# Attention and mixture-of-experts block: slot embeddings in the first steps, first scores between projections, expert weight loads after the moves

## The diff under test

Slot embeddings: their load goes to GpSimd's queue at the start, statistics to the end of step -3, normalisation and transposes to the end of step -1. The gain and bias, times `scale`, are applied as per-partition operands in ScalarE's copies out of PSUM after the transpose, in place of two GpSimd operations on the whole tensor. The load of `x` for blocks 4 to 15 is issued in the first group of loads. The norm's gain and bias are loaded at step 2. Score rounds of the fill stand in slots 0 to 7 of step -1 in place of 11 to 18. In the expert phase each move is cut in two (halves of the batch rows) with a semaphore for each half, the combining rounds wait for their own half, and the next pair's `Wg` and `Wu` loads wait for the moves of the previous half. The value bias's copy goes from VectorE to ScalarE.

```diff
 AT_FILL = {
-    "rows": (11, 12, 13, 14, 15, 16, 17, 18), "maxT": 19, "max_parts": 19,
+    "rows": (0, 1, 2, 3, 4, 5, 6, 7), "maxT": 8, "max_parts": 8,
...
         load_ctx(2, 2)
+        sp.dma_start(x_all[:, 4:B], x[4:B].rearrange("b n d -> n b d")).then_inc(x_in[1], 16)
...
-        def later_inputs():
-
-            sp.dma_start(x_all[:, 4:B], x[4:B].rearrange("b n d -> n b d")).then_inc(x_in[1], 16)
-            sp.dma_start(slot[:], a["slot_embeds"].rearrange("(j two) s d -> (two s) j d", two=2)).then_inc(slot_in, 16)
-            for t, n, rows in ((slot_g, "slot_g", P), (slot_b, "slot_b", P), (scale, "scale", P), (keep["norm_g"], "norm_g", N), (keep["norm_b"], "norm_b", N)):
-                sp.dma_start(t[:], a[n].partition_broadcast(rows)).then_inc(slot_in, 16)
...
-            if t == -2:
-                later_inputs()
             store_keys(b, t)
...
+            if t == 2:
+                for n in ("norm_g", "norm_b"):
+                    sp.dma_start(keep[n][:], a[n].partition_broadcast(N)).then_inc(norm_in, 16)
...
         for i in range(NBUF):
             pool.memset(qt[i][:].bitcast(F32), 0.0).then_inc(qt_zero, 1)
+        pool.dma_start(slot[:], a["slot_embeds"].rearrange("(j two) s d -> (two s) j d", two=2)).then_inc(slot_in, 16)
...
                 pool.wait_ge(x_in[1], 16)
                 residual(4 * t + 4, 4 * t + 8)
 
-            gain, bias = (v[:].rearrange("p (o d) -> p o d", o=1).broadcast_to([P, SC, D]) for v in (slot_g, slot_b))
-            if t == B - 3:
-                pool.wait_ge(slot_norm, SC)
-                pool.wait_ge(slot_gain, 2)
-                nc.gpsimd.tensor_tensor(slot[:], slot[:], gain, ALU.mult).then_inc(slot_scaled, 1)
-            if t == B - 2:
-                pool.wait_ge(slot_scaled, 1)
-                nc.gpsimd.tensor_tensor(slot[:], slot[:], bias, ALU.add).then_inc(slot_ready, 1)
...
         def slot_embeddings():
 
-            dve.wait_ge(slot_in, 16 * 6)
-            nc.vector.tensor_scalar(slot_g[:], slot_g[:], scale[:], None, ALU.mult).then_inc(slot_gain, 1)
-            nc.vector.tensor_scalar(slot_b[:], slot_b[:], scale[:], None, ALU.mult).then_inc(slot_gain, 1)
+            dve.wait_ge(slot_in, 16)
             for j in range(SC):
                 nc.vector.bn_stats(slot_st[:, j, :], slot[:, j, :]).then_inc(slot_stats, 1)
             for j in range(SC):
...
         def slot_normalised():
 
+            dve.wait_ge(gains_in, 48)
+            nc.vector.tensor_scalar(slot_sb[:], slot_gb[:], scale[:], None, ALU.mult).then_inc(slot_gain, 1)
             dve.wait_ge(slot_means, SC)
             dve.wait_ge(slot_rstd, 1)
...
             if t == -3:
                 probability_pads()
-                value_bias()
+                slot_embeddings()
+            if t == -2:
+                bias_through_output()
             if t == -1:
-                bias_through_output()
-            if t == B - 4:
-                slot_embeddings()
-            if t == B - 3:
                 slot_normalised()
+            if t == B - 1:
+                dve.wait_ge(norm_in, 32)
...
+        with nc.allow_non_contiguous_dma(reason="two small vectors, one value per partition"):
+            act.dma_start(slot_gb[:, 0, :], a["slot_g"].rearrange("(c p) -> p c", p=P)).then_inc(gains_in, 16)
+            act.dma_start(slot_gb[:, 1, :], a["slot_b"].rearrange("(c p) -> p c", p=P)).then_inc(gains_in, 16)
+        act.dma_start(scale[:], a["scale"].partition_broadcast(P)).then_inc(gains_in, 16)
...
-            if t == B - 1:
+            if t == -3:
+                act.wait_ge(vec_in, 32)
+                nc.scalar.activation(bv_bc[:], bv_col[:].rearrange("p (c o) -> p c o", o=1).broadcast_to([P, 2, N]), ACT.Copy).then_inc(bvb_ready, 1)
+            if t == -1:
+                act.wait_ge(slot_gain, 1)
                 for g in range(SC // 2):
                     act.wait_ge(seT_done, g + 1)
-                    nc.scalar.activation(seT[:, :, 2 * g * P:(2 * g + 2) * P], rows_ps[:, g % 2, :].rearrange("p (c s) -> p c s", c=2),
-                                         ACT.Copy).then_inc(seT_ready, 1)
+                    for c in range(2):
+                        nc.scalar.activation(seT[:, c, 2 * g * P:(2 * g + 2) * P], out_ps[g % 2][:, 2 * c * P:(2 * c + 2) * P], ACT.Identity,
+                                             scale=slot_sb[:, 0, c:c + 1], bias=slot_sb[:, 1, c:c + 1]).then_inc(seT_ready, 1)
...
-                        pe.wait_ge(bov_ready, 1)
+                        pe.wait_ge(seT_ready, SC)
...
                 part(s, b, t, trip)
-            if t == -2:
+            if t == -3:
                 pe.wait_ge(w_in["o"], 16)
                 pe.wait_ge(bvb_ready, 1)
                 for kc in range(2):
                     mm = nc.tensor.matmul(bvo_ps, bv_bc[:, kc, :], w["o"][:, kc, :], start=(kc == 0), stop=(kc == 1))
                 mm.then_inc(bvo_done, 1)
-            if t == B - 1:
-                pe.wait_ge(slot_ready, 1)
-                pe.wait_ge(max_lo, B)
+            if t == -1:
+                pe.wait_ge(bov_ready, 1)
                 for g in range(SC // 2):
+                    pe.wait_ge(slot_norm, 2 * g + 2)
                     if g >= 2:
-                        pe.wait_ge(seT_ready, g - 1)
+                        pe.wait_ge(seT_ready, 2 * (g - 1))
                     for c in range(2):
                         for j in range(2):
-                            mm = nc.tensor.transpose(rows_ps[:, g % 2, (2 * c + j) * P:(2 * c + j + 1) * P], slot[:, 2 * g + j, c * P:(c + 1) * P], ident[:])
+                            mm = nc.tensor.transpose(out_ps[g % 2][:, (2 * c + j) * P:(2 * c + j + 1) * P], slot[:, 2 * g + j, c * P:(c + 1) * P], ident[:])
                     mm.then_inc(seT_done, 1)
...
                     u = 4 * pair + 2 * h + e
-                    sp.wait_ge(eo_ready, 2 * u + 2)
-                    sp.sem_inc(waited, 1)
-                    if not first:
-                        sp.wait_ge(comb_done, 4 * (2 * pair + h - 1))
                     dst = eo_pair[h][e * SL:(e + 1) * SL].rearrange("s (t two) d -> s t two d", two=2)
-                    for odd in range(2):
-                        sp.dma_start(dst[:, :, odd, :], eo[e][odd * SL:(odd + 1) * SL]).then_inc(eo_moved[h][e], 16)
+                    for g in range(2):
+                        sp.wait_ge(eo_ready, 2 * u + g + 1)
+                        sp.sem_inc(waited, 1)
+                        if not first and g == 0:
+                            sp.wait_ge(comb_done, 4 * (2 * pair + h - 1))
+                        for odd in range(2):
+                            sp.dma_start(dst[:, 2 * g:2 * g + 2, odd, :], eo[e][odd * SL:(odd + 1) * SL, 2 * g:2 * g + 2]).then_inc(eo_moved[h][e][g], 16)
...
                     pool.wait_ge(wl_ready[e], pair + 1)
+                    if not first:
+                        pool.wait_ge(eo_moved[1][e][1], 32 * pair)
                     pool.sem_inc(waited, 1)
                     load_gate_up(pool, a, keep, e, pair + 1)
...
                         if not (first and h == 0):
-                            dve.wait_ge(eo_moved[1 - h][e], 32 * pair + 32 * h)
+                            dve.wait_ge(eo_moved[1 - h][e][g], 32 * pair + 32 * h)
...
                         if c % 2 == 1 and prev:
+                            if r % 2 == 0:
+                                for x in range(2):
+                                    pe.wait_ge(eo_moved[1 - h][x][r // 2], 32 * pair + 32 * h)
                             if r == 0:
-                                for x in range(2):
-                                    pe.wait_ge(eo_moved[1 - h][x], 32 * pair + 32 * h)
                                 pe.wait_ge(comb_in, 16 * pair + 16 * h)
...
             if last:
-                for x in range(2):
-                    pe.wait_ge(eo_moved[1][x], 32 * pair + 32)
                 for r in range(4):
+                    if r % 2 == 0:
+                        for x in range(2):
+                            pe.wait_ge(eo_moved[1][x][r // 2], 32 * pair + 32)
                     pe.wait_ge(acc_ready, 4 * (2 * pair + 1) + r - 1)
                     combine(2 * pair + 1, 1, r)
```

More of the change, by code:

```diff
@@ L171, in attention_phase @@
     slot, seT = sb("slot", [P, SC, D], F32), keep["seT"]
-    slot_g, slot_b, scale = sb("slot_g", [P, D], F32), sb("slot_b", [P, D], F32), sb("scale", [P, 1], F32)
+    slot_gb, slot_sb, scale = sb("slot_gb", [P, 2, 2], F32), sb("slot_sb", [P, 2, 2], F32), sb("scale", [P, 1], F32)
     slot_st, slot_mv, slot_rs = sb("slot_st", [P, SC, 6], F32), sb("slot_mv", [P, SC, 2], F32), sb("slot_rs", [P, SC], F32)
     slot_ve = sb("slot_ve", [P, SC], F32)
-    slot_in, slot_gain, slot_stats, slot_means, slot_var, slot_rstd, slot_norm, slot_scaled, slot_ready, seT_done, seT_ready = (
+    slot_in, slot_gain, slot_stats, slot_means, slot_var, slot_rstd, slot_norm, seT_done, seT_ready, norm_in = (
```

(17 more changed lines are left out.)

## The program it belongs to

```python
def layernorm(x, g=1, b=0): ...            # over the last axis, eps 1e-5

# x (16,100,256), ctx (16,361,256); 16 heads of 16
x = x + attention(layernorm(x), ctx, ctx, mask)           # Wq, Wk, Wv, Wo with biases
h = layernorm(layernorm(x), norm_g, norm_b)               # (16,100,256)
se = layernorm(slot_embeds, slot_g, slot_b) * scale       # 16 experts x 64 slots x 256
logits = einsum('bnd,esd->bnes', h, se)
dispatch = softmax(logits, axis=1)                        # over the 100 tokens
combine = softmax(logits over all 1024 slots)
slots = einsum('bnd,bnes->besd', h, dispatch)
gate = gelu(slots @ Wg[e] + bg[e]);  up = slots @ Wu[e] + bu[e]     # 256 -> 512
eout = (gate * up) @ Wd[e] + bd[e]                        # 512 -> 256
out = x + einsum('bns,bso->bno', combine, eout)
```

## The kernel as it stood

| | us |
|---|---|
| median of three runs (lowest to highest) | 1232.62 (1227.69 to 1235.58) |
| profiled execution, its own time | 1230.74 |
| its span in the profile | 1229.0 |
| TensorE busy (PE) | 1094.6 (89%) |
| VectorE busy (DVE) | 701.0 (57%) |
| ScalarE busy (ACT) | 576.1 (47%) |
| GpSimd busy (POOL) | 344.7 (28%) |

### Profiler output for the unedited kernel

How to read it: one execution, slowest core, us unless ns; L and a number is a source line. 1 busy time by engine, 2 the same in 40 slices (tenths; PEclk the granted TensorE clock), 3 DMA queues, 4 the chain that set the end, 5 groups by cost and what they waited for, 6 DMA issues and landing times.

```text
span 1229.0 us, 22101 instructions
## 1 busy us (share of the span) xinstructions
PE 1094.6 (89%) x7172; PEld 865.6 (70%) x7172; DVE 701.0 (57%) x1250; ACT 576.1 (47%) x1079; POOL 344.7 (28%) x351
## 2 busy tenths in 40 slices
PE   5389899999785888789989989899899899999996
PEld 3256666666562544478878878788788788888885
DVE  5246677777734888644545645555555545555443
ACT  2147678778553888733323333333324334343321
POOL 5137777668772533210010100100100100100000
PEclk8659999999857999889999989999999999999998
DMA  7836576667301634432142232422422331423022
GB/s 176 193 73 167 134 158 164 150 147 165 81 1 35 172 101 107 124 126 62 39 124 72 60 103 70 100 82 63 133 70 55 107 87 38 124 70 75 20 62 71
DMA packets 114565, 121.74 MB, mean 99 GB/s; under 512 B 45096, under 2 KB 105188, under 8 KB 114516
## 3 DMA queue, kind: packets, MB, share of 16 engines
q1 hardware_dynamic: 102188, 80.69, 27.7%
q0 software_dynamic: 10688, 39.62, 10.7%
q10 hardware_dynamic: 1640, 0.80, 0.3%
HBM read 74.13 MB, written 29.93 MB: 85 GB/s over the span
## 4 chain that ended last, share of the span: by engine, by line
PE 53%; issue 3%; DVE 1%; ACT 1%; DVEq 0%; ACTq 0%
PE down L1493 15%; PE gate L1454 14%; PE up L1454 14%; PE mix L1428 5%; PE mix L1421 5%; DVE gate_sb L1336 0%; ACT hid_h L1399 0%; DVE hid_l L1341 0%; DVE slot_l L1309 0%; DVE wd_l L1347 0%; ACT gate_sb L1395 0%; ACT slot_h L1379 0%; DVE x L1318 0%; DVEq L1545 0%; DVEq L1335 0%
## 5 line engine op out<-in xcount | busy, mean ns | idle before, releaser
L1395 ACT ACTIVATE gate_sb<-gate,bgu 128x512 f32<-128x512 f32 x128 | 88.1, 688 | 249.8 <-PE gate L1454 236.3
L391 POOL TENSOR_TENSOR p_l<-p_f,p_h 121x800 f16<-121x800 f32 (+1 forms) x96 | 163.3, 1719 | 89.8 <-ACT p_h L631 89.8
L1399 ACT ACTIVATE hid_h<-gate_sb 128x512 fp32r<-128x512 f32 x128 | 80.9, 632 | 183.2 <-DVE gate_sb L1336 183.2
L1336 DVE SCALAR_TENSOR_TENSOR gate_sb<-up,bgu,gate_sb 128x512 f32<-128x512 f32 x128 | 96.0, 750 | 116.5 <-PE up L1454 110.6
L485 DVE TENSOR_REDUCE head_max<-at_rows 100x2 f32<-100x722 f32 x128 | 116.4, 909 | 63.6 <-PE at_rows L697 63.6
L1493 PE MATMUL down<-wd_h,hid_h 128*128 128x256 f32 x512 | 150.7, 294 | 0.6 <-DVE hid_l L1341 0.6
L1493 PE MATMUL down<-wd_h,hid_l 128*128 128x256 f32 x512 | 144.8, 283 | 0.0
L1493 PE MATMUL down<-wd_l,hid_h 128*128 128x256 f32 x512 | 144.7, 283 | 0.0
L1341 DVE TENSOR_TENSOR hid_l<-gate_sb,hid_h 128x512 fp32r<-128x512 f32 x128 | 88.7, 693 | 94.2 <-ACT hid_h L1399 94.2
L626 ACT ACTIVATE p_f<-at_cols 121x800 f32<-121x800 f32 (+1 forms) x96 | 79.8, 831 | 52.9 <-PE at_cols L709 51.0
L1164 POOL DMA_DIRECT2D wd<-in_Wd x16 | 12.2, 764 | 321.9 <-DVE eo L1359 301.5
(11 more groups left out here) (144 smaller groups left out, 2282.3 us busy)
## 6 DMA issues: line engine op xcount, KB each, us to landing
eo_pair<-eo SPq DMA_DIRECT2D x64, 256.0 KB, 3.7
k_parts<-kq_n SPq DMA_DIRECT2D x16, 724.0 KB, 4.2
kt<-k_parts SPq DMA_DIRECT2D x32, 362.0 KB
wgu<-in_Wg POOLq DMA_DIRECT2D x16, 512.0 KB, 7.9
wgu<-in_Wu POOLq DMA_DIRECT2D x16, 512.0 KB, 8.7
wd<-in_Wd POOLq DMA_DIRECT2D x16, 512.0 KB, 6.1
combine<-combT SPq DMA_DIRECT2D x16, 400.0 KB, 4.2
dispatch<-dispT SPq DMA_DIRECT2D x16, 400.0 KB
```

The costliest lines, as they stand in the source:

```text
L391: nc.gpsimd.tensor_tensor(p_l[i][0:kn, :, 0:N], p_f[i][0:kn], p_h[i][0:kn, :, 0:N], ALU.subtract).then_inc(p_low, 1)
L1336: nc.vector.scalar_tensor_tensor(gate[c % 2][:], up_ps[c % 2][:], bu_col(bgu, pair, e, c), gate[c % 2][:], ALU.add, ALU.mult).then_inc(hid ...
L1395: nc.scalar.activation(gate[c % 2][:], gate_ps[c % 2][:], ACT.Gelu, bias=bg_col(bgu, pair, e, c)).then_inc(gelu_ready, 1)
L1399: nc.scalar.activation(hid_h[:, c, :], gate[c % 2][:], ACT.Copy).then_inc(hidh_ready, 1)
```

## Forecast, written ahead of the run

TensorE, busy for 89% of the span, was taken to bound the kernel almost everywhere. 20 + 3 + 5 + 2.5 + 10 - 3.5 = 37 us, plus 2 us for clock, made 39 us: 1193.5 us, range 1178 to 1208.

## Measured

Change in run time: -4.2%.

| | before | after |
|---|---|---|
| median (us) | 1234.05 (1227.69 to 1235.58, 4 runs) | 1179.82 (1179.06 to 1184.3, 4 runs) |
| ratio after to before | | 0.9577, 95% interval 0.9535 to 0.962 |
| profiled execution, its own time | 1230.74 | 1184.3 |
| its span | 1229.0 | 1182.5 |
| TensorE busy | 1094.6 (89%) | 1081.0 (91%) |

A forecast was written before the change was run, and what follows sets the result against it.

The forecast's parts named there:

- the gain in the fill: Fill: TensorE's 11.43 us wait for the keys' residue shrinks because `x` and slot embeddings load earlier; 10 us, 3.5 given back.
- the held loads as a cause: Experts, combining matmuls: holding back `Wg` and `Wu`, with a first round needing half a move, saves 20 us.
- 20 us for the waits: Experts, idle time before combining matmuls: 20 of the 21.3 us before the last wait go.
- 2 us for the clock in the whole kernel: Whole kernel: matmuls no longer run at half clock after the removed idle stretches; an estimated 2 us.
- 3 us at the end: Last combining wait: two of four rounds run under the second half's move, half of 5.78 us, some 3 us saved.
- 10 us in the fill: Fill: earlier loads ahead of the second block's key store, and scores between the projections, save 10 us.
- 3.5 us for the slot work there: Fill: 3.5 us lost to slot statistics, normalisation and transposes, and to the first score blocking projections until its keys arrive.
- the first score that blocks the projections: Fill: projections wait behind it for its keys; in the 3.5 us loss and the 1245 us slow case.
- 5 us for the normalisation's stall: Attention: TensorE's 5.16 us idle behind the slot normalisation goes as that moves into the first steps; 5 us saved.
- 2.5 us for the transposes and their copies: End of attention, near 368 us: slot transposes and their copies leave the last steps, saving 2.5 us.
- Attention was forecast at 14 us less: Attention including the fill: terms of 5, 2.5 and 10 us saved, less 3.5 us given back.

## Review

### Why the prediction came out as it did

Predicted were 1193.5 us with a range of 1178 to 1208, that is 39 us less than before; measured were 1179.82 us, 54 us less (52 by the ratio). The direction and most of the places were right. Two steps were wrong, the gain in the fill and the held loads as a cause, one term was too large and three were too small.

**Main cause of the outcome.** About 33 of the 52 us come from cutting the moves of the experts' outputs in halves, each with a semaphore of its own. With that cut alone the kernel took 1195.3 us against 1229.73 (ratio 0.9732), with the whole expert part of the change 1193.49 us (0.9724). A whole move is two DMAs. In the kernel before, the second was issued beside the `Wd` load for the pair of experts that begins and took 9.5 us to land at the first boundary between pairs; TensorE stood waiting at six of the seven boundaries. With halves, the first half's two DMAs are issued 2.0 and 1.3 us ahead of that load and land in 2.4 us.

**The held loads as a cause: wrong.** The prediction gave 20 us to two things together, the `Wg` and `Wu` loads held back and the first combining round that needs only half a move. Holding those loads alone did nothing (1229.94 us against 1229.73, waits 26.4 us of 27.0). The hold stands behind `Wd` and catches only the second expert's `Wg` and `Wu`. What the prediction said of crowding was right in kind: with `Wd` and all loads behind it held until the moves had landed, whole moves sufficed (1198.97 us against 1226.93, only the last wait of 5.7 us left). At the one boundary of the kernel before where `Wd` happened to be issued 2.0 us behind the move and not 0.5, there was no wait either. The smaller size does part by itself: with halves issued without their head start the kernel took 1208.61 us against 1226.93, with 13.1 us of waits left.

**20 us for the waits: right, but the clock behind them too small.** The idle time at the six boundaries went from 21.3 us to nothing, as forecast. But the matmuls behind a wait had run partly at the lower clock (four of them 1.69 us for 1.02), and over the experts the same matmuls took 8.0 us less, or 11.5 us in two traces whose first 52 us ran at the same clock. The prediction had set 2 us for the clock in the whole kernel.

**3 us at the end: 4.8 us.** The last wait and the 16 matmuls behind it took 5.70 + 5.78 us before and 2.53 + 1.94 + 0.20 + 2.00 us after. The wait is 3.0 us shorter, as forecast. The other 1.8 us are matmul time that not every trace shows: with the expert part alone the same 16 matmuls took 5.36 us.

**10 us in the fill (the steps before step 0) less 3.5 us for the slot work there: wrong.** The wait of 11.43 us for the residue of the keys (what rounding leaves of them) fell to 1.60 us, but 7.53 us of waiting for the first block's queries appeared in front of the first score, and the maxima of the first block came 6.9 us earlier (57.29 for 64.20), not 10. Which part of the 6.9 us the earlier loads brought and which the new order of the score rounds was not measured apart. The slot normalisation, transposes and copies cost 8.5 us in series between those maxima and step 0, not 3.5. So the fill gained nothing (+1.6 us at step 0). The prediction did count the first score that blocks the projections as a risk, though it named the keys and not the queries.

**5 us for the normalisation's stall: too large.** The stall of 5.16 us lay between the maxima of step 13 and those of step 14. Without it that stretch took 20.47 us for 22.22, only 1.75 us less: its scores now waited 2.26 us for a DMA of the keys and 1.00 us for VectorE. Taking the statistics and gain products out of the stretch before it, between the maxima of steps 12 and 13, which the prediction did not price, gave another 1.7 us for certain. The two traces show 4.35 us (21.44 to 17.09), but in six traces of the old code that stretch took 18.8 to 21.5 us at mean granted clocks of 1.00 to 0.84; whether the change keeps the clock up there is not shown.

**2.5 us for the transposes and their copies: too small, 6.3 us.** ScalarE, which goes in order, copied the transposed slots ahead of the last block's last exponential, so the whole chain behind waited. The rows of the kernel before (start, duration):

```profile
368.93 1.08 ACT L671 ACTIVATE seT<-at_rows 128x512 f32<-128x512 f32 x2 [3.10 <-PE at_rows L835]
370.27 1.09 ACT L671 ACTIVATE seT<-at_rows 128x512 f32<-128x512 f32 x2 [0.26 <-PE at_rows L835]
371.25 0.83 ACT L626 ACTIVATE p_f<-at_cols 119x800 f32<-119x800 f32 x1
...
373.06 1.70 POOL L391 TENSOR_TENSOR p_l<-p_f,p_h 119x800 f16<-119x800 f32 x1 [5.45 <-ACT p_h L631]
```

GpSimd stood idle for 5.45 us before its last piece; from step 14's maxima to routing the change gained 6.3 us, and all six traces of the old code agree within 0.1 us. With the normalisation, transposes and copies put back to their old steps and all else changed, the end of attention cost 9.35 us more and step 0 began 8.5 us earlier. In that trace moving the slot work was worth 2.7 us at the start of routing, but the medians are 8.9 us apart (1188.71 and 1179.82), so its worth is open between the two.

**Where luck helped.** Attention was forecast at 14 us less and came out 12.5 us less in the two traces (7.2 to 12.5 against all six of the old code). That is near only because the fill's missing 6.5 us and the low price at the end of attention offset each other.

**Sum, by the two traces:** attention -12.5, routing -1.9 (no code changed there; the granted clock was 0.94 for 0.91, and traces of the old code spread by 2.8 us), experts -32.1.

### What to carry to other kernels

When a small move is late, look at which of its DMAs is the late one and at what is issued beside it, on any queue. A head start of 2 us for the part that is needed first did away with the same waits as holding every load back. A wait put in front of loads must be checked against the order of issue: it is worth nothing if the crowding loads stand ahead of it. Price a wait of TensorE by the idle time and the slower matmuls behind it, and a stall that you remove by what the engine will wait for next. Price work moved into a pipeline's fill by what stands in series there, not by what it costs where it came from. Before you split a gain into pieces of a few us, see how far traces of unchanged code differ: here routing began anywhere from 381.5 to 386.8 us.

### What the runs showed of the hardware

- Of two equal DMAs of 256 KB issued 0.6 us apart at the first boundary between pairs, the first landed after 3.2 us and the second after 9.5 us, while 640 KB for `Wd` and `bd` were issued between and behind them on another queue, and 2 MB more followed. With nothing beside them the two took 3.3 and 3.9 us, and the same two times when those loads began 2.0 us after the first. Around the first boundary the loads' queue moved 2.75 MB in 768 packets, 3.6 KB each, and the moves' queue 0.52 MB in 544 packets, 1.0 KB each.
- The Trainium skill (DMA: Bandwidth & Descriptors, "Queues, rings and completion order") says that each DMA engine goes round its queues and takes a whole packet from one before it turns to the next. If turns go by the packets that the profile counts, the queue with the smaller ones gets the smaller part of the bytes. The late second DMA fits that, but no run here changed the size of a packet, so it is not shown.
- A wait of 4.73 us in front of TensorE was followed by 5 us at a mean granted clock of 0.66.
